# Queries stored in stack order, fetched by one load per block of heads; keys by two; order tables set anew

**Profiler page.** How to read it: one execution, slowest core, us unless ns; L and a number is a source line. 1 busy time by engine, 2 the same in 40 slices (tenths; PEclk the granted TensorE clock), 3 DMA queues, 4 the chain that set the end, 5 groups by cost and what they waited for, 6 DMA issues and landing times.

```text
span 1382.7 us, 16784 instructions
## 1 busy us (share of the span) xinstructions
PE 1060.2 (77%) x5140; PEld 841.6 (61%) x5140; DVE 733.7 (53%) x1718; ACT 572.6 (41%) x1347; POOL 574.1 (42%) x622
## 2 busy tenths in 40 slices
PE   6420599991685996999699599879968978996993
PEld 5310488871453884777578477657747857775772
DVE  4411677551372673676377377647738654652332
ACT  2611376650331643445255355534525443542330
POOL 2575133332554345346244444724635342531222
PEclk9855699995795987889799789979979896965555
DMA  9783687644002003021201302210130220102000
GB/s 296 253 299 133 230 287 251 250 160 70 15 1 63 7 5 69 8 31 41 36 9 28 69 7 34 56 19 18 28 62 7 32 42 9 32 26 29 9 5 4
DMA packets 68909, 104.63 MB, mean 76 GB/s; under 512 B 13035, under 2 KB 45269, under 8 KB 63317
## 3 DMA queue, kind: packets, MB, share of 16 engines
q1 hardware_dynamic: 63668, 93.07, 24.1%
q0 software_dynamic: 4096, 8.40, 2.2%
q10 hardware_dynamic: 1056, 2.10, 0.5%
HBM read 66.01 MB, written 37.52 MB: 75 GB/s over the span
## 4 chain that ended last, share of the span: by engine, by line
PE 54%; DMA 10%; POOL 10%; DVE 9%; issue 7%; ACT 5%; SPq 3%; another core or an unknown queue 2%; POOLq 0%; ACTq 0%; DVEq 0%
DMA wt<-q_dram 6%; PE U L1095 6%; PE OA L1300 5%; PE M L1283 5%; PE U L1099 5%; PE U L1096 5%; PE M L1289 4%; PE M L1315 4%; PE Y L1099 3%; DVE xin L946 3%; POOL h_lo L559 3%; PE Y L1095 2%; PE M L1280 2%; PE Y L1096 2%
## 5 line engine op out<-in xcount | busy, mean ns | idle before, releaser
L559 POOL TENSOR_TENSOR h_lo<-h,h_hi 128x512 fp32r<-128x512 f32 x128 | 165.3, 1294 | 240.3 <-ACT h_hi L722 239.9
L1040 DVE TENSOR_REDUCE nmax<-M 128x4 f32<-128x512 f32 x128 | 87.6, 684 | 191.7 <-PE M L1283 191.1
L746 ACT ACTIVATE pr<-M,nmax 128x128 f32<-128x128 f32 x512 | 145.8, 373 | 67.5 <-DVE nmax L1040 67.4
L716 ACT ACTIVATE h<-U 128x512 f32<-128x512 f32 x128 | 76.4, 597 | 229.1 <-PE U L1099 228.9
L1300 PEld LDWEIGHTS OA<-vst,pT 128*128 128x128 f32 x1024 | 153.6, 220 | 13.4 <-ACT pT L751 1.1
L1300 PE MATMUL OA<-vst,pT 128*128 128x9 f32 x1024 | 143.8, 268 | 0.7 <-ACT pT L751 0.7
L1280 PE MATMUL M<-mneg,ident_r 128*128 128x512 f32 x128 | 76.1, 595 | 82.3 <-DMA wt<-q_dram 82.3
L987 DVE SCALAR_TENSOR_TENSOR h<-h,U 128x512 f32<-128x512 f32 x128 | 87.7, 685 | 94.0 <-ACT h L716 86.2
L1095 PE MATMUL U<-xn_hi,w_hi 128*128 128x512 f32 x256 | 131.0, 512 | 8.1 <-DVE h L991 5.0
L751 ACT ACTIVATE pT<-M 128x512 f32<-128x512 f32 x128 | 76.2, 595 | 91.4 <-PE M L1289 90.2
L1099 PE MATMUL U<-xn_lo,w_hi 128*128 128x512 f32 x256 | 112.2, 438 | 0.0
(11 more groups left out here) (297 smaller groups left out, 2339.5 us busy)
## 6 DMA issues: line engine op xcount, KB each, us to landing
wt<-w_dram SPq DMA_DIRECT2D x23, 1024.0 KB, 4.7
w_dram<-wt SPq DMA_DIRECT2D x8, 1024.0 KB
wt<-q_dram SPq DMA_DIRECT2D x96, 64.0 KB
xs_dram<-xr SPq DMA_DIRECT2D x1, 5888.0 KB, 19.6
ys_dram<-acc SPq DMA_DIRECT2D x12, 256.0 KB, 2.1
key_stack<-k_dram SPq DMA_DIRECT2D x48, 64.0 KB
wt<-k_dram SPq DMA_DIRECT2D x48, 64.0 KB
ys_dram<-part SPq DMA_DIRECT2D x11, 256.0 KB, 2.1
```

Of the source, the lines that this page charges most:

```text
L559: nc.gpsimd.tensor_tensor(h_lo[i % 4][:, :], h32[i % 3][:, :], h_hi[i % 4][:, :].bitcast(fp32), ALU.subtract).then_inc(lo_done, 1)
L746: done = nc.scalar.activation(pr[i % 2][:, c], bank[:, c], ACT.Exp, bias=nmax[i % 4][:, r:r + 1])
L1040: nc.vector.tensor_reduce(nmax[i % 4][:, :], m_bank(("s", i))[0][:, :].rearrange("p (h k) -> p h k", h=HB), AX.X, ALU.max, negate=True).th ...
```

**Starting point.**

- time, median of 3 runs: 1384.52 us (1381.83 to 1389.23)
- the profiled execution's own time: 1384.45 us
- its span: 1382.7 us
- mean granted TensorE clock: 0.807
- PE busy: 1060.2 us (77%)
- PE weight loads busy (overlap PE): 841.6 us (61%)
- DVE busy: 733.7 us (53%)
- ACT busy: 572.6 us (41%)
- POOL busy: 574.1 us (42%)
- chain that ended last: PE, DMA, POOL, DVE, issue: 54%, 10%, 10%, 9%, 7%
- `wt<-q_dram` in that chain: 6%
- DMA issues `wt<-q_dram`: 96, of 64 KB each
- DMA issues `key_stack<-k_dram` and `wt<-k_dram`: 48 and 48, of 64 KB each
- DMA issues `q_dram<-q_hi` and `q_dram<-q_lo`: 8 and 8, of 256 KB each

**Task.**

```python
q = _split_heads(query @ Wq.T + bq)
k = _split_heads(key @ Wk.T + bk)
v = _split_heads(value @ Wv.T + bv)
scores = jnp.einsum('bhqd,bhkd->bhqk', q, k) / np.sqrt(D_K)
scores = jnp.where(mask[:, None, :, :] == 0, jnp.float32(-1000000000.0), scores)
p_attn = jax.nn.softmax(scores, axis=-1)
attn = jnp.einsum('bhqk,bhkd->bhqd', p_attn, v)
```

**Patch.** The query buffer in DRAM gets three parts in stack order (high, high, low) inside each block of heads, and the high part is stored twice. A block's 24 rows then lie one behind the other and are fetched by one load: four loads of 192 KB a group where there were twelve of 64 KB. The key buffer is ordered in the same way with two parts; a block takes one load of 16 partitions (high, low) and one of 8 (high again): eight loads where there were twelve. The counts that are waited for follow. All order tables have new numbers; in SyncE's, `q_in` comes right behind `q_out` (a mask load stood between them), and `k` comes earlier.

```diff
-SP_AT = {"x": -80, "m": 86.36, "k": 107.78, "v": 117.84, "q_out": 118.22, "q_in": 134.97, "store": 233.34}
+SP_AT = {"x": -79.1, "k": 90.86, "m": 91.11, "v": 117.93, "q_out": 120.27, "q_in": 120.53, "store": 232.68}
...
-PE_AT = {"xnT": -22.71, "logits": -16.05, "up": -1.24, "down": 6.44, "cbc": 12.83, "back": 103.94, "nxT": 110.9,
-         "q": 111.78, "s": 118.2, "pt": 122.48, "pv": 126.08, "onT": 144.82, "wo": 146.63, "f_xt": 181.33,
-         "f_g": 184.32, "f_u": 184.68, "f_ht": 202.83, "f_dn": 210}
+PE_AT = {"xnT": -22.49, "logits": -13.97, "up": -1.22, "down": 6.6, "cbc": 12.78, "back": 103.77, "nxT": 110.99,
+         "q": 112.17, "s": 118.33, "pt": 122.86, "pv": 126.07, "onT": 144.81, "wo": 148.15, "f_xt": 182.1,
+         "f_g": 184.42, "f_u": 185.03, "f_ht": 202.79, "f_dn": 209.84}
...
-        k_dram, q_dram = dram("k_dram", (NG, 2, HB, DK, HB * NT)), dram("q_dram", (NG, 2, HB, DK, HB * NT))
+        k_dram, q_dram = dram("k_dram", (NG, HB, 2, DK, HB * NT)), dram("q_dram", (NG, HB, 3, DK, HB * NT))
...
-                rows = k_dram[g].rearrange("t j d (i n) -> t (j d i) n", i=HB)
                 for t, src in ((0, k_hi), (1, k_lo)):
-                    sp.dma_start(rows[t], src[g % 2][:, :].bitcast(fp32)).then_inc(k_stored[g % 2], 16)
+                    sp.dma_start(k_dram[g, :, t].rearrange("j d (i n) -> j (d i) n", i=HB), src[g % 2][:, :].bitcast(fp32)).then_inc(k_stored[g % 2], 16)
...
-            def stacked(dst, src, g, parts, loaded):
-                for t, part in enumerate(parts):
-                    for j in range(HB):
-                        sp.dma_start(dst[g % 2][32 * j + DK * t:32 * j + DK * (t + 1), :, :].rearrange("p i n -> p (i n)").bitcast(fp32),
-                                     src[g, part, j]).then_inc(loaded[g % 2], 16)
+            def keys(g):
+                for j in range(HB):
+                    for t, parts in ((0, slice(0, 2)), (2, slice(0, 1))):
+                        rows = k_dram[g, j, parts].rearrange("t d c -> (t d) c")
+                        first = 32 * j + DK * t
+                        sp.dma_start(kst[g % 2][first:first + rows.shape[0], :, :].rearrange("p i n -> p (i n)").bitcast(fp32), rows).then_inc(k_loaded[g % 2], 16)
+
+            def queries(g):
+                for j in range(HB):
+                    sp.dma_start(qst[g % 2][32 * j:32 * j + STK, :, :].rearrange("p i n -> p (i n)").bitcast(fp32),
+                                 q_dram[g, j].rearrange("t d c -> (t d) c")).then_inc(q_loaded[g % 2], 16)
...
                 elif what == "q_out":
-                    rows = q_dram[i].rearrange("t j d (i n) -> t (j d i) n", i=HB)
-                    sp.wait_ge(q_hi_done, i + 1)
-                    for t, src, made in ((0, q_hi, q_hi_done), (1, q_lo, q_lo_done)):
+                    for t, src, made in ((0, q_hi, q_hi_done), (1, q_hi, q_hi_done), (2, q_lo, q_lo_done)):
                         sp.wait_ge(made, i + 1)
-                        sp.dma_start(rows[t], src[:, :].bitcast(fp32)).then_inc(q_stored, 16)
+                        sp.dma_start(q_dram[i, :, t].rearrange("j d (i n) -> j (d i) n", i=HB), src[:, :].bitcast(fp32)).then_inc(q_stored, 16)
```

More of the change, by code:

```diff
@@ L45 @@
 GROUP = 96.0
-PE_AT = {"xnT": -22.71, "logits": -16.05, "up": -1.24, "down": 6.44, "cbc": 12.83, "back": 103.94, "nxT": 110.9,
-         "q": 111.78, "s": 118.2, "pt": 122.48, "pv": 126.08, "onT": 144.82, "wo": 146.63, "f_xt": 181.33,
-         "f_g": 184.32, "f_u": 184.68, "f_ht": 202.83, "f_dn": 210}
-ACT_AT = {"xnT": -21.52, "logits": -8.93, "tanh": -0.24, "hi": 4.82, "cbc": 13.22, "nxT": 109.82, "q": 110.57,
-          "exp": 120.17, "pt": 124.92, "onT": 145.21, "f_xt": 184.23, "f_g": 185.55, "f_ht": 203.96}
@@ L51 @@
[L51 to L56, removed]
@@ L57 @@
-SP_AT = {"x": -80, "m": 86.36, "k": 107.78, "v": 117.84, "q_out": 118.22, "q_in": 134.97, "store": 233.34}
+PE_AT = {"xnT": -22.49, "logits": -13.97, "up": -1.22, "down": 6.6, "cbc": 12.78, "back": 103.77, "nxT": 110.99,
+         "q": 112.17, "s": 118.33, "pt": 122.86, "pv": 126.07, "onT": 144.81, "wo": 148.15, "f_xt": 182.1,
+         "f_g": 184.42, "f_u": 185.03, "f_ht": 202.79, "f_dn": 209.84}
+ACT_AT = {"xnT": -22.45, "logits": -8.59, "tanh": -0.15, "hi": 3.64, "cbc": 13.36, "nxT": 109.85, "q": 111.25,
+          "exp": 120.48, "pt": 124.91, "onT": 144.78, "f_xt": 182.51, "f_g": 185.55, "f_ht": 204.52}
@@ new lines @@
+DVE_AT = {"mix": -36.71, "ln": -31.6, "lnx": -23.96, "xnT": -15.6, "logits": -12.63, "places": -7.98, "gated": 1.69,
+          "swiglu": 3.29, "combine": 27.78, "last": 100.8, "back": 107.31, "a_ln": 107.48, "a_lnx": 109.23,
+          "mask": 110.6, "q": 111.14, "max": 120.45, "o": 146.36, "wo": 149.06, "f_ln": 174.44, "f_x0": 177.59,
+          "f_x2": 179.78, "f_gu": 187.14, "f_h0": 192.05, "f_h2": 196.04, "f_dn": 215.71}
+POOL_AT = {"gather": -79.89, "ln": -27.39, "logits": 3.86, "lo": 4.87, "acc": 30.93, "resid": 105.52, "a_ln": 106.15,
+           "f_ln": 171.72, "f_x1": 179.71, "f_x3": 184.78, "f_h1": 192.97, "f_h3": 197.19}
@@ L446, in _ @@
             for g in range(2):
-                stacked(kst, k_dram, g, (0, 1, 0), k_loaded)
+                keys(g)
                 values(g)
@@ L456, in _ @@
                     sp.wait_ge(m_full, m_at["s", (i - 1) * TG * HB - 1] + 1)
-                    stacked(kst, k_dram, i, (0, 1, 0), k_loaded)
+                    keys(i)
                 elif what == "q_out":
-                    rows = q_dram[i].rearrange("t j d (i n) -> t (j d i) n", i=HB)
-                    sp.wait_ge(q_hi_done, i + 1)
-                    for t, src, made in ((0, q_hi, q_hi_done), (1, q_lo, q_lo_done)):
+                    for t, src, made in ((0, q_hi, q_hi_done), (1, q_hi, q_hi_done), (2, q_lo, q_lo_done)):
                         sp.wait_ge(made, i + 1)
-                        sp.dma_start(rows[t], src[:, :].bitcast(fp32)).then_inc(q_stored, 16)
+                        sp.dma_start(q_dram[i, :, t].rearrange("j d (i n) -> j (d i) n", i=HB), src[:, :].bitcast(fp32)).then_inc(q_stored, 16)
                 elif what == "q_in":
-                    sp.wait_ge(q_stored, 16 * 2 * (i + 1))
+                    sp.wait_ge(q_stored, 16 * 3 * (i + 1))
                     if i >= 2:
                         sp.wait_ge(m_full, m_at["s", (i - 1) * TG * HB - 1] + 1)
-                    stacked(qst, q_dram, i, (0, 0, 1), q_loaded)
+                    queries(i)
                 elif what == "v" and i >= 2:
@@ L735, in _ @@
                     if i >= 1:
-                        act.wait_ge(q_stored, 16 * 2 * i)
+                        act.wait_ge(q_stored, 16 * 3 * i)
                     nc.scalar.activation(q_hi[:, :], bank[:, :], ACT.Identity, bias=qk_bias[:, 0:1]).then_inc(q_hi_done, 1)
@@ L1277, in _ @@
                         pe.wait_ge(mask_made, b + 1)
-                        pe.wait_ge(q_loaded[g % 2], 16 * 12 * (g // 2 + 1))
-                        pe.wait_ge(k_loaded[g % 2], 16 * 12 * (g // 2 + 1))
+                        pe.wait_ge(q_loaded[g % 2], 16 * HB * (g // 2 + 1))
+                        pe.wait_ge(k_loaded[g % 2], 16 * 2 * HB * (g // 2 + 1))
                     nc.tensor.matmul(bank[:, :], ident_r[:, :], mneg[b % 2][:, :].unsqueeze(1).broadcast_to([P, HB, S]), start=True, stop=False)
```

**After the run.** The kernel now needs 1.5% more time.

| | before | after |
|---|---|---|
| time, median of 10 runs | 1381.44 us (1373.79 to 1389.23) | 1401.98 us (1391.86 to 1413.28) |
| ratio | | 1.0146, 95% interval 1.0103 to 1.0189 |
| the profiled execution's own time | 1384.45 us | 1396.55 us |
| its span | 1382.7 us | 1394.8 us |
| TensorE's eight waits for the query loads | 82.3 us | 96.2 us |

The account below looks back on a forecast made before the run. It took TensorE to be bound by its wait for the query transfer in each of eight groups. Loads save 4.0 us, a third store costs 0.9, the mask load returns 0.45: 3.5 a group, 28 off 1384.5, about 1356 us (1326 to 1384).

Parts of the forecast that it names:

- The stores: Query stores ahead of each group's loads: a third store of 256 KB adds 0.9 us, at 287 GB/s.
- The loads: Query loads before each group's first scores: four take 7.9 us where twelve took 11.9, saving 4.0 us.
- The end follows this wait: TensorE's eight waits for the queries, 82.3 us: nearly every microsecond taken off this chain comes off the end.
- The key loads bring nothing: Key loads also get shorter, but TensorE worked through them (1.00 busy), so they save nothing.
- The tables count as zero: New order tables move most entries by one or two units at most: counted as zero, with the range widened.
- The way to the other side: Slower, about 1400 us, chance 0.09: loads at old rate, third store 7 us in all, orders about a microsecond a group.

**Why the prediction was wrong.**

The prediction was 1356 us (1326 to 1384); the kernel took 1401.98. The main cause is the form of the three query stores. Their outermost dimension became 4, the DMA engines were busy only to 0.26 while nothing else ran (the busy time of some 4 of 16), and in the group shown the stores took 13.1 us to the first load instead of 3.3. TensorE waits for them in every group. With the stores of the changed kernel cut into one for each block of heads, and nothing else touched, it took 1351.69 us.

- **The stores: the step that failed.** The prediction priced "a third store of 256 KB" at 0.9 us, with the 287 GB/s of a slice with the old stores. It counted bytes and kept the old form's rate, though the diff changes the form: `(j d i)`, one run of 128 rows, became `j (d i)`, four runs. From the first store to the first load it added 8.4 to 10.0 us a group, not 0.9. The kernel before with only this form of store, still two of them, took 1433.8 us (one run) against 1379.67, so it is not the third store. With the rows ordered so that the stores have 32 outermost, three stores of the same bytes took 3.8 to 5.5 us to the first load, where two of the old form took 2.9 to 4.0: for stores on many engines the price was not far off.
- **The loads: right, and undersized.** The prediction took 11.9 us for the old loads, from their rate alone, and for the new ones the middle between no gain and three times the speed, 7.9; so it saved 4.0 us a group. From the first load to the scores it fell from 14.8 to 6.9 us in the group shown, 8.0 us. The new loads were sized well; the old ones, with all that lies between issue and scores, were taken too short. Against the stores this gain leaves a net loss, and TensorE's waits grew by 13.9 us in all.
- **The end follows this wait: nearly right.** With the two old-form stores of the kernel before replaced by two of the new form, the waits grew by 53.9 us and the profiled span by 49.4. In the changed kernel the waits grew by 13.9 us and the span by 12.1.
- **The key loads bring nothing: nearly right, but the key stores were left out.** The wait of DVE for the first gather of expert results, which stands beside the first two groups' key loads while TensorE does nothing, only went from 24.2 to 23.3 us. The key stores have the same new form as the query stores, and the prediction did not price them. With them in the queue of the first stage, the last store of weights landed 10.9 us after its issue instead of 5.2, and the first load of expert weights started at 147.0 us instead of 142.2. With the key transfers put back alone the kernel took 1390.32 us. In the traces 4 us of the difference are already there when the attention starts; the rest is TensorE's busy time at another granted clock (0.810 against 0.819), and why the clock differed was not tried.
- **The tables count as zero: right.** The kernel before with the new tables took 0.9968 of its time (0.9925 to 1.0011).
- **The way to the other side.** About 1400 us was named for a slower kernel, and that is close, but by loads that stay slow, a third store of 0.9 us and a microsecond a group for the tables. None of these happened, so the closeness is chance.

The trace of the kernel before held the warning. Loads of 8 rows left the DMA share at 0.40 in one slice and at 0.52 on the average of eight (1087 to 1095), and with stores of 128 rows it reached 0.88; after the change it was 0.71 with loads of 24 rows and 0.26 with stores of four runs. In this kernel the share rises with the rows of the outermost dimension. The prediction used that for the loads and not for the stores.

The Trainium skill, page "DMA: Bandwidth & Descriptors", section "Why a DMA increments its semaphore by 16 and not by 1", states the rule: a copy runs on the largest number of engines, up to 16, that divides the slowest dimension (other than 1) of both its access patterns. By it the new stores have 4 engines, a 24-row load 12 and an 8-row load 8. The traces agree: 0.26 of 16 is 4.2 engines while the stores run alone, 0.71 is 11.4 in the first slice of the 24-row loads, and 0.52 is 8.3 on the average of eight slices of the 8-row loads. These are shares of busy time and no count of engines, and single slices scatter, as other transfers join in (0.64 to 1.03 for the 24-row loads). The runs test the rule on the stores; for the loads no run changes the number of engines alone.

**What to carry to other kernels.**

When a layout is changed so that a load gets longer runs, write out the outermost dimension of the store that fills it as well: a dimension that no longer merges can cost the store more than the load gains (here 9.9 us against 8.0 in the group shown). If the order of the rows is free, choose one in which both sides have many rows outermost: with the three parts innermost, same bytes and same number of query transfers, the kernel took 1304.76 us, though its key transfers were changed with it. If the order is not free, cutting the store along the small dimension helps, at the price of more issues (6.8 to 8.3 us from the first store to the first load, against 3.8 to 5.5; 1351.69 us).

**What the runs showed of the hardware.**

- Stores whose outermost dimension is 4 were slower to issue. One key store of the new form held SyncE for up to 4.07 us, the old form mostly for 1.1 to 1.4 (2.10 at the longest), and the issue of other transfers between them grew as well: a store of weights took 3.09 us to issue where it had taken 1.25. Another one landed 10.9 us after its issue instead of 5.2, so that a load that has nothing to do with the keys started later.
- Loads of 8 rows of 8 KB were through sooner when the 8 partitions were every third one. Where the first 24 key loads run, with some gathers beside them, the slice 316 to 320 moved 150 GB/s at a DMA share of 0.53, and with 8 neighbouring partitions 87 GB/s at 0.68. The issue of twelve such loads took longer, though: 7.93 us against 4.03. The rows that are read are the same; why the destination matters was not tried.
- While TensorE stood still for the stores, its granted clock went from 1.00 through 0.70 in the slice 661 to 662 to 0.50, the lower of its two levels (1.2 GHz), and was still there when the scores began. Matmuls of 128x512 that took 0.39 to 0.40 us at the upper level, just before the wait, took 0.63 just behind it.
